# The last two units of two expert stages reach the tokens by one-hot products

## The diff under test

`KEPT = 2`. The results of units n-2 and n-1 of each stage are not scattered; they stay in `ysb`. VectorE builds for each of them a table from token to slot (in the second stage with the gates in it) after units 4 and 6 of the first stage, 4 and 9 of the second. TensorE transposes the tables (five tiles of 128 tokens each), ScalarE and VectorE copy them out of PSUM, and after the last down product TensorE multiplies each by `ysb` into one PSUM tile for each 128 tokens. In the first stage `yg` is added in the same PSUM tile by a product with the identity; in the second the sum is one more VectorE addition for each tile. Since some rows of `token_y` are no longer written by a scatter, SyncE fills all of it with zeros first, ahead of the first expert weights.

```diff
+KEPT = 2
+        kept1 = sb("kept1", [P, KEPT, T], scope=arena)
+        KEPT_AFTER = ((4, 6), (4, 9))
+        def scattered(m):
+            return 8 * (M1_TILES - KEPT) if m == 1 else 0
@@ SyncE
             def results(m):
-                    sp.wait_ge(d_y[b], 8 * (r["n"] + r["before"]))
+                    sp.wait_ge(d_y[b], 8 * (r["n"] - KEPT) + scattered(m))
...
             sp.wait_ge(S["v_h"], TT)
+            zeros = (busy[:, 0:D], busy[:].bitcast(F32)[:, 0:D])
+            for m in range(2):
+                for k in range(MOE[m]["k"]):
+                    y = token_y[m][k * TPAD:(k + 1) * TPAD, :].rearrange("(t p) d -> p t d", p=P)
+                    load(y, zeros[m].unsqueeze(1).broadcast_to([P, TT, D]), "d_zero")
             for j in range(6):
                 expert_weights(0, j)
...
-                sp.wait_ge(S["v_h"], 5 * TT + t + 1)
+                sp.wait_ge(S["v_h"], 6 * TT + t + 1)
@@ GpSimd
-                    if j >= 1:
+                    if j == 0:
+                        pool.wait_ge(S["d_zero"], 48)
+                    elif j <= n - KEPT:
                         scatter(j - 1)
-                scatter(n - 1)
@@ ScalarE, units
+                    elif m == 0 and j == n - 1:
+                        act.wait_ge(S["p_oh"], 1)
+                        a.copy(kept_at[0][:, 0], ps[:, 6, :].bitcast(BF16)[:, 0:T]).then_inc(S["a_oh"], 1)
+                    elif m == 1 and j >= n - KEPT:
+                        l = j - n + KEPT
+                        act.wait_ge(S["p_oh"], 3 + l)
+                        a.copy(kept_at[1][:, l, 0:4 * P], ps[:, 6, :]).then_inc(S["a_oh"], 1)
@@ VectorE
+                def last_units(l):
+                    u = float(n - KEPT + l)
+                    link(v.tensor_scalar(slot_k[:, l, 0:K], slotf[:, 0:K], u, None, ALU.subtract))
+                    for k in range(K):
+                        for t in range(TT):
+                            if K == 1:
+                                ins = v.tensor_scalar(one_last[m][:, l, k, t, :], pos_r[:], slot_k[:, l, k, t:t + 1],
+                                                      None, ALU.is_equal)
+                            else:
+                                ins = v.tensor_scalar(one_last[m][:, l, k, t, :], pos_r[:], slot_k[:, l, k, t:t + 1],
+                                                      gate[:, k, t:t + 1], ALU.is_equal, ALU.mult)
+                    if K == 1:
+                        ins.then_inc(S["v_ol"], 1)
+                        return
+                    link(ins)
+                    v.tensor_tensor(one_last[m][:, l, 0], one_last[m][:, l, 0], one_last[m][:, l, 1], ALU.add)                        .then_inc(S["v_ol"], 1)
...
                     product(j, 1)
+                    if j in KEPT_AFTER[m]:
+                        last_units(KEPT_AFTER[m].index(j))
             def routed(t):
-                dve.wait_ge(S["d_yg"], 32)
-                v.scalar_tensor_tensor(out=h[0:rows, t, :], in0=yg[0][0:rows, 0, t, :],
+                dve.wait_ge(S["p_cmb"], t + 1)
+                v.scalar_tensor_tensor(out=h[0:rows, t, :], in0=ps[0:rows, TILE_BANK[t], 0:D],
...
+            for t in range(TT):
+                rows = P if t < TT - 1 else LAST
+                dve.wait_ge(S["p_cmb"], TT + t + 1)
+                dve.wait_ge(S["v_h"], 5 * TT + t + 1)
+                v.tensor_tensor(h[0:rows, t, :], h[0:rows, t, :], ps[0:rows, TILE_BANK[t], 0:D], ALU.add)\
+                    .then_inc(S["v_h"], 1)
@@ TensorE
+                def kept_across(l):
+                    pe.wait_ge(S["v_ol"], KEPT * m_ + l + 1)
...
+                    for t in range(TT):
+                        k = P if t < TT - 1 else LAST
+                        if m_ == 0:
+                            ins = nc.tensor.transpose(ps[:, 6 + l, :].bitcast(BF16)[:, t * P:t * P + k],
+                                                      one_last[0][0:k, l, 0, t, :], identb[0:k, 0:k])
+                            continue
+                        at = ps[:, 6, t * P:t * P + P] if t < TT - 1 else ps[:, 7, 0:LAST]
+                        ins = nc.tensor.transpose(at, one_last[1][0:k, l, 0, t, :], ident[0:k, 0:k])
+                    ins.then_inc(S["p_oh"], 1)
+                def combine():
+                    pe.wait_ge(S["a_oh"], 1 if m_ == 0 else 1 + KEPT)
+                    pe.wait_ge(S["v_oh2"], 1 if m_ == 0 else 1 + KEPT)
+                    pe.wait_ge(S["a_y"], n + before)
+                    if m_ == 0:
+                        pe.wait_ge(S["d_yg"], 32)
+                    for t in range(TT):
+                        k = P if t < TT - 1 else LAST
+                        o = ps[0:k, TILE_BANK[t], 0:D]
+                        if m_ == 0:
+                            mm(o, identb[0:k, 0:k], yg[0][0:k, 0, t, :], start=True, stop=False)
+                        for l in range(KEPT):
+                            ins = mm(o, kept_at[m_][:, l, t * P:t * P + k], ysb[m_][:, (n - KEPT + l) % 2, :],
+                                     start=(m_ == 1 and l == 0), stop=(l == KEPT - 1))
+                        ins.then_inc(S["p_cmb"], 1)
...
+                    elif m_ == 0 and j == n - 1:
+                        for l in range(KEPT):
+                            kept_across(l)
+                    elif m_ == 1 and j >= n - KEPT:
+                        kept_across(j - n + KEPT)
                     up_rest(j, 0)
...
                 down(n - 1)
+                combine()
```

More of the change, by code:

```diff
@@ L198, in build @@
         slot_m = sb("slot_m", [P, 2, TT])
+        slot_k = sb("slot_k", [P, KEPT, 2, TT])
         slot_r = sb("slot_r", [P, 2, TT])
@@ L276, in build @@
         one_first = sb("one_first", [P, TT, P], scope=arena)
+        kept1 = sb("kept1", [P, KEPT, T], scope=arena)
+        xg_all = xg[:].rearrange("p j d -> p (j d)")
+        xg_free = xg_all.bitcast(BF16)[:, 2 * DW * M1_TILES:]
+        one_last = [xg_free[:, 0:KEPT * TT * P].rearrange("p (l k t n) -> p l k t n", l=KEPT, k=1, t=TT),
+                    xg_all[:, 0:KEPT * 2 * TT * P].rearrange("p (l k t n) -> p l k t n", l=KEPT, k=2, t=TT)]
+        kept_at = [kept1[:].rearrange("p l n -> p (l n)").bitcast(BF16)[:, 0:KEPT * T].rearrange("p (l n) -> p l n", l=KEPT),
+                   kept1[:]]
+        KEPT_AFTER = ((4, 6), (4, 9))
         arena.close()
@@ L305, in build @@
         S = {n: ctx.enter_context(nc.semaphore(n)) for n in """
-            d_gam d_x0 d_x0b d_w0b d_wub d_x1 d_x2 d_w0 d_w1 d_w2 d_wu d_att d_ssm d_tx d_out
+            d_zero d_gam d_x0 d_x0b d_w0b d_wub d_x1 d_x2 d_w0 d_w1 d_w2 d_wu d_att d_ssm d_tx d_out
             d_xg0 d_xg1 d_xg2 d_xg3 d_xg4 d_xg5 d_xg6 d_xg7 d_xg8 d_ya d_yb d_yg d_yg2
@@ L309, in build @@
             g_const g_pad g_sq a_beta g_wout g_hb g_ssm
-            v_c v_rp v_rs v_mx v_ix v_lr a_s1 a_pstd a_cv a_dtr a_ssr v_wug v_weff v_acc v_h v_bn v_mv v_xn v_xt v_qe v_ki v_vi v_pre v_clip v_oi v_ot
+            v_c v_rp v_rs v_mx v_ix v_lr a_s1 a_pstd a_cv a_dtr a_ssr v_wug v_weff v_acc v_h v_bn v_mv v_xn v_xt v_qe v_vi v_pre v_clip v_oi v_ot
             v_var v_lg v_oh v_te v_gt v_ht v_cv v_u v_one g_mix a_root v_id v_src v_inv v_la v_av v_gm v_mix v_dtx v_ys v_yz
-            v_x2 v_fc v_cs v_qc v_kc v_vc a_qe a_ki a_vi v_f0 v_first v_val
+            v_x2 v_fc v_cs v_qc v_kc v_vc a_qe a_ki a_vi v_ol v_oh2 v_f0 v_first v_val
             a_sq a_xp a_s12 a_std a_xt a_rx a_qf a_vf a_at a_of a_ot a_ex a_gt a_sg a_y a_cp a_z a_xs a_dt
-            a_dec a_ysq a_fc a_f1
-            p_ch p_st p_ht p_tr p_rt p_qk p_v p_sc p_av p_otr p_proj p_lg p_rk p_inv p_gt p_gu p_y p_in p_dt p_g
+            a_dec a_ysq a_fc a_f1 a_oh
+            p_oh p_cmb p_ch p_st p_ht p_tr p_rt p_qk p_v p_sc p_av p_otr p_proj p_lg p_rk p_inv p_gt p_gu p_y p_in p_dt p_g
             p_seg p_xs p_ys p_ssq p_out p_fc p_f2""".split()}
@@ L807, in result @@
                     if j >= 2:
-                        act.wait_ge(d_y[j % 2], j // 2 * 16 + 8 * before)
+                        act.wait_ge(d_y[j % 2], j // 2 * 16 + scattered(m))
                     a.copy(ysb[m][:, j % 2, :], ps[:, 4 + j % 2, 0:D]).then_inc(S["a_y"], 1)
@@ L1246, in experts @@
                         gathered(j // 2 + 2)
+                    elif m == 0 and j == n - 1:
+                        dve.wait_ge(S["p_oh"], 2)
+                        v.tensor_copy(kept_at[0][:, 1], ps[:, 7, :].bitcast(BF16)[:, 0:T]).then_inc(S["v_oh2"], 1)
+                    elif m == 1 and j >= n - KEPT:
+                        l = j - n + KEPT
+                        dve.wait_ge(S["p_oh"], 3 + l)
+                        v.tensor_copy(kept_at[1][:, l, 4 * P:T], ps[:, 7, 0:LAST]).then_inc(S["v_oh2"], 1)
                     product(j, 0)
                     product(j, 1)
+                    if j in KEPT_AFTER[m]:
+                        last_units(KEPT_AFTER[m].index(j))
             def routed(t):
                 rows = P if t < TT - 1 else LAST
-                dve.wait_ge(S["d_yg"], 32)
```

(12 more changed lines are left out.)

## The program it belongs to

```python
h = tokens(x)
h = h + attn0(layernorm(h))
# top-1: out[token] = silu(x @ w1[e]) * (x @ w2[e]) @ w3[e], in bfloat16, times max_prob
h = h + moe_top1(layernorm(h))
h = h + mamba_block(layernorm(h))
# top-2: sum over the two chosen experts, times the gate of each
h = h + moe_top2(layernorm(h))
```

## Baseline

| | before |
|---|---|
| median of 3 runs | 394.62 us (393.29 to 397.32) |
| the profiled execution's own time | 394.35 us |
| its span in the profile | 392.6 us |
| mean granted TensorE clock, share of full speed | 0.924 |
| TensorE busy (matmuls) | 340.7 us, 87% |
| VectorE, ScalarE, GpSimd busy | 178.5, 141.1, 100.8 us |
| the chain that ended last, by engine | PE 69%, DVE 14%, ACT 6%, DMA 6% |
| the chain's share in the transfer of `yg` from `token_y` | 1.7% |

### One profiled run, no edit

The page is one execution under the profiler, slowest core; times in us unless marked ns, Lnnn a source line. Parts: engine busy times, 40 slices in busy tenths (PEclk is TensorE's granted clock), DMA queues, the critical chain, the costliest instruction groups (busy, mean ns, idle before and its releaser), DMA issues.

```text
span 392.6 us, 7062 instructions
## 1 busy us (share of the span) xinstructions
PE 340.7 (87%) x2746; PEld 287.0 (73%) x2746; DVE 178.5 (45%) x471; ACT 141.1 (36%) x287; POOL 100.8 (26%) x132
## 2 busy tenths in 40 slices
PE   4999949699789999939888899869899999999960
PEld 2999935487578999934456465757799999999960
DVE  3786788676722222206697852448212121212113
ACT  3997223962222222222576143240312221222110
POOL 4299515000043442210204102001332323220110
PEclk9999987968869999986898999988999999999995
DMA  7933219960663991026004999020289999999304
GB/s 240 365 79 87 66 57 261 255 152 2 173 176 101 249 242 36 10 55 165 0 0 111 279 244 253 21 67 6 65 229 261 257 245 253 239 249 238 108 32 135
DMA packets 28707, 59.51 MB, mean 152 GB/s; under 512 B 10081, under 2 KB 15234, under 8 KB 28674
## 3 DMA queue, kind: packets, MB, share of 16 engines
q1 hardware_dynamic: 26274, 53.48, 53.0%
q0 software_dynamic: 2400, 5.57, 5.3%
HBM read 55.12 MB, written 3.92 MB: 150 GB/s over the span
## 4 chain that ended last, share of the span: by engine, by line
PE 69%; DVE 14%; ACT 6%; DMA 6%; issue 3%; SPq 1%; POOL 0%; DVEq 0%; POOLq 0%
PE ps L1653 15%; PE ps L1678 13%; PE ps L1665 9%; PE ps L1402 8%; PE ps L1394 4%; PE ps L1461 3%; DVE cv L1313 3%; PE ps L1596 2%; PE ps L1516 2%; PE ps L1467 2%; DMA yg<-token_y 2%; DMA xg<-token_x,src_id 2%; PE ps L1629 2%; PE ps L1808 1%; DMA xw<-in_xw 1%
## 5 line engine op out<-in xcount | busy, mean ns | idle before, releaser
L1653 PE MATMUL ps<-xgt,wup 128*128 128x128 f32 x576 | 70.5, 279 | 3.0 <-DVE ht L1239 2.6
L1653 PEld LDWEIGHTS ps<-xgt,wup 128*128 128x128 f32 x576 | 69.1, 195 | 3.4 <-issue 3.4
L1239 DVE TENSOR_TENSOR ht<-sg,ps 128x384 f32<-128x384 f32 (+1 forms) x56 | 27.7, 496 | 78.0 <-ACT sg L802 74.2
L599 POOL DMA_INDIRECT xg<-token_x,src_id x26 | 25.3, 972 | 129.6 <-DVE src_id L1209 81.8
L1678 PE MATMUL ps<-wdn,ht 128*128 128x192 f32 x288 | 53.8, 335 | 0.0
L1678 PEld LDWEIGHTS ps<-wdn,ht 128*128 128x128 f32 x288 | 46.1, 190 | 3.1
L606 POOL DMA_INDIRECT token_y<-ysb,row_id x28 | 27.5, 981 | 67.6 <-ACT ysb L809 67.6
L1394 PE MATMUL ps<-busy 128*128 128x512 bf16 x96 | 34.4, 477 | 11.4 <-DVE h L1254 6.9
L802 ACT ACTIVATE sg<-ps 128x384 f32<-128x384 f32 (+1 forms) x56 | 24.8, 444 | 50.1 <-PE ps L1665 49.4
L1402 PE MATMUL ps<-weff,xp 128*128 128x193 f32 x240 | 40.1, 328 | 0.5 <-ACT xp L657 0.5
L1402 PEld LDWEIGHTS ps<-weff,xp 128*128 128x128 f32 x240 | 39.4, 191 | 1.4 <-DVE weff L916 1.4
(11 more groups left out here) (298 smaller groups left out, 493.4 us busy)
## 6 DMA issues: line engine op xcount, KB each, us to landing
wup<-in_m_w SPq DMA_DIRECT2D x16, 576.0 KB
wup<-in_m_w SPq DMA_DIRECT2D x48, 192.0 KB
wdn<-in_m_w SPq DMA_DIRECT2D x16, 576.0 KB
wup<-in_m_w SPq DMA_DIRECT2D x12, 384.0 KB, 5.0
wup<-in_m_w SPq DMA_DIRECT2D x36, 128.0 KB, 4.4
wdn<-in_m_w SPq DMA_DIRECT2D x12, 384.0 KB, 5.4
xw<-in_xw SPq DMA_DIRECT2D x2, 784.0 KB, 10.9
wall<-in_w_sh SPq DMA_DIRECT2D x2, 768.0 KB, 9.3
```

The source lines that it names most:

```text
L599: g.indirect_dma_start(xg[:, j, :], None, token_x[m], bass.IndirectOffsetOnAxis(ap=src_id[:, j:j + 1], axis=0))\
L1239: v.tensor_tensor(ht[:, j % 2, s, 0:half], sg[:, s, 0:half], ps[:, 2 * s + 1, 0:half], ALU.mult)\
L1653: mm(ps[:, 2 * s + g, c * P:c * P + P], up[:, col:col + P], xgt[:, 0, j * P:j * P + P], start=(c == 0), stop=False)
```

## On the chip

The kernel now needs 2.7% less time.

| | before | after |
|---|---|---|
| median | 395.64 us (393.29 to 397.32, 4 runs) | 384.68 us (384.0 to 386.41, 4 runs) |
| ratio to before, 95% interval | | 0.9734 [0.9668, 0.9799] |
| span of the profiled execution | 392.6 us | 384.7 us |
| mean granted TensorE clock | 0.924 | 0.933 |
| TensorE, VectorE busy | 340.7, 178.5 us | 345.8, 190.5 us |

The kernel is 11.0 us faster by the medians and 10.5 us by the ratio. In a second, longer comparison (in the experiments) the ratio was 0.9708 [0.9669, 0.9748].

The account below looks back on a forecast made before the run. The prediction took each expert stage's end to be bound by a round trip through memory, not by TensorE. Savings of 4.4 us (first stage) and 5.7 us (second) sum to 10.1 us, for 384.6 us, range 381.5 to 388.5.

Parts of the forecast that it names:

- First stage, 4.4 us for the trip: End of the first expert stage: h starts near 172.4 us instead of 176.8, saving 4.4 us.
- The transposes' price of about 1 us in each stage: On TensorE in each expert stage: ten added transposes cost about 1 us, by the 0.17 us of a product.
- Second stage, 5.7 us: End of the second expert stage: the output leaves from about 382.7 us instead of 388.4, saving 5.7 us.
- The sums with `yg`: Second stage's end: yg asked for near 375.0 us, sums start near 378.4, the second choice's end near 382.2.
- the products with the tables: Second stage's end on TensorE: ten short products, overlapping the sums, copy and products from 380.6 to 382.8 us.
- The zero fills, hidden: Ahead of the first weights: 1,920 rows take about 11 us, absorbed by the empty DMA slice at 88 to 98 us.
- the way to the other side: Before the first stage: zeros drain three times as slowly, token rows queue some 15 us, about 400 us; slower-by-over-1% chance 0.04.
- The tables: On VectorE during the expert units: they are built in its idle time.

## Review

### Why the prediction was right, and where it missed

The forecast was 384.6 us, and 384.68 us was measured. The main cause is the one that was forecast: the ends of both expert stages no longer wait for a scatter to memory and a load back. With the change in the first stage alone the kernel was 7.5 us faster (ratio 0.9811), in the second alone 5.7 us (0.9856), with both 10.5 us by the ratio of the first comparison (0.9734 [0.9668, 0.9799]) and 11.6 us in a longer one (0.9708 [0.9669, 0.9748]).

- *First stage, 4.4 us for the trip.* Right. From the last cast to the first sum it was 6.39 us before and 1.02 us after, 5.4 us less, and the ten transposes cost 0.8 us of the chain: 4.6 us net. The first product with `yg` did not wait for its load, as forecast. The transposes' price of about 1 us in each stage came out (0.8 and 1.0 us), though not by its working: ten at 0.17 us are 1.7 us.
- *What the first stage's sum left out.* The forecast let the gain of the first stage end at the first sum. There is a second term behind it. While the trip ran, TensorE stood still for 6.9 us; the granted clock then was 0.51 (1.2 GHz) for the 14 warm-up products behind it (they keep TensorE at work until the tiles of the next layer norm are there), which took 6.04 us and made the transposes of the next layer norm wait. Without the trip the clock stayed at 1.00 (2.4 GHz), the 13 of them that the trace has took 2.97 us, and the way from the first sum to the transposed copy of the normed tiles fell from 9.37 to 7.17 us: 2.2 us more. With the trip left as it was but TensorE kept busy through it, the clock stayed at 1.00 and this stretch was 7.13 us, set by VectorE's sums and norms; with 28 warm-up products after the change it was 10.19 us, and the whole kernel 2.7 us slower than with 14. So both the clock and the place of these products in the chain are shown. That the 2.2 us come back in the total is borne out by the first stage's 7.5 us (four runs; 4.4 us lies outside the interval of 5.2 to 9.8) but not by the kernel with the filled trip, whose total (ratio 0.9973 [0.9922, 1.0024]) is compatible with 2 us and with none.
- *Second stage, 5.7 us.* The mechanism was right. The sums with `yg` came as forecast against the last copy to `ysb`: asked for 5.8 us before it (5.6 forecast), and the last of them over 1.7 us behind its start (1.6 forecast). The term that was mis-sized is the products with the tables, ten of 0.17 us, from a row that counts 24 matmuls for two units. Those two units have 12 down products, so a float32 product is two matmuls in that row, and the ten took 3.63 us in place of about 1.8. They, not the sums with `yg`, set the end now. The output started to leave 2.0 us behind the last copy in place of 8.8, 5.9 us earlier net of the 1.0 us that the ten transposes added; but its tiles then followed at the pace of the products, and it took 0.7 us longer. From the last copy to the end 13.0 us became 6.9: 5.1 us net.
- *The zero fills, hidden.* Right, and mis-sized: 11 us were forecast from the 3.4 us in which the loads of `yg` brought 576 rows, which is the time from their issue to the first sum and not a rate. The three fills were issued within 1 us, and each landed at most 4.8 us after its issue; the DMA engines' busy share from 50 to 98 us grew from 0.59 to 0.68, 4.3 us. With the fills alone the kernel took 398.0 us against 397.92 (ratio 0.999 [0.9947, 1.0033]), so the way to the other side that was named, weights and token rows pushed back, did not come up.
- *The tables.* VectorE is 12 us busier in all, and the second stage's units grew by the transposes alone (102.42 us in place of 101.43 from VectorE's first product to the last copy). Right there; in the first stage differences of over 3 us between profiles of unaltered units hide what the tables might cost.

By parts the sum is 4.6 + 2.2 + 5.1 = 11.9 us, where 10.1 was forecast; it lies within the intervals of both comparisons, whose ratios give 10.5 and 11.6 us. That the forecast time was met to a tenth of a microsecond is luck. The forecast left out 2.2 us of gain and had 0.6 us too much in the second stage, the first comparison came out 1.4 us under the sum of the parts, and the median of before rose from 394.62 us, when the forecast was made, to 395.64 (394.62 less 10.1 is, besides, 384.5 and not 384.6).

### What to carry to other kernels

- Where a stage ends with a scatter to memory and a load back, only its last units need another way. Two units kept on the chip let the scatters of the others land, and the load run, behind their products (one unit alone was not tried); the price is the tables' transposes and one product for each unit and tile.
- A wait in which TensorE stands still is to be costed beyond its end: read the granted clock of the products behind it, and whether these are in the chain. Filler products that bridge a gap become a link of the chain when they last longer than what they bridge: 14 of them at full clock just fitted under VectorE's 7.1 us here, 14 at half clock and 28 at full clock did not.
- Before a product is costed from a row with a count, divide that count by the products of the source; a float32 product was two matmuls here, a float32 transpose one.

### What the runs showed of the hardware that was not expected

- The same 512-column bf16 product took 431 ns each behind 6.9 us without work, at a granted clock of 0.51, and 228 ns behind work, at 1.00 (6.04 us / 14 and 2.97 us / 13). How much of the half clock falls on these products differs from one execution to the next: two more kernels with the trip left had 13 of them in 5.0 us at a mean granted clock of 0.56 and 0.59. The three took 8.7 to 9.4 us from the first sum to the transposed copy, and the four with TensorE at work and 14 warm-up products took 7.13 to 7.17 us.
- 1.23 MB of zeros, in rows of 384 and 768 bytes out of one small tile, took 4 to 5 us of the 16 DMA engines, beside other transfers (busy share from 50 to 98 us 0.59 without them, 0.68 and 0.70 with them).
- The clock also falls in stretches that the change does not touch, at other places in each execution: in the profile of the kernel after, the first 16 up products of the first stage's second unit took 3.61 us at a granted clock of 0.55, where the kernel before had 2.02 us at 1.00. For the first unit's 16 it was the other way round, 2.02 us at 1.00 after and 3.35 us at 0.58 before. No run here told what sets that.
